# A recurrent block on one core: the tail's products, its last norm and its gating rewritten

## The chip, the cores and the metric

One Trainium2 chip, one of its cores. The metric is the device time of one execution in microseconds. TensorE (PE) multiplies, VectorE (DVE), ScalarE (ACT) and GpSimd (POOL) work elementwise, SyncE (SP) starts transfers. Everything is fp32.

## What is computed

x is (8 batches, 512 steps, 128). A recurrence runs over the 512 steps, its output is added to x and normed, and a gated feed-forward part follows, added and normed again:

```python
u = x @ Wi.T + bi;  sp = x @ Ws.T + bs
state = tanh(state @ A.T + u_t @ B.T) + sp_t     # 512 times, one after the other
y_t = state @ C.T
x1 = layernorm(x + y @ Wo.T + bo)                # eps 1e-5, no scale or shift
h = silu(x1 @ wg.T) * (x1 @ wu.T)                # 128 -> 384
out = layernorm(x1 + h @ wd.T)                   # 384 -> 128
```

## The kernel before

Columns are (step, batch) pairs. A block is 16 steps, 128 columns (BLK); there are 32 blocks, and LAST is 31. The kernel keeps h, the tanh alone, and folds all that the state adds into products with x. In each step TensorE multiplies the 8 columns of h by A into a bank that already holds the block's input part, and ScalarE takes the tanh. In the gaps while the tanh runs, TensorE does the other products of neighbouring blocks: a hand-written list in `period` says which product goes behind which step. The first norm's sum of block k is made in period k+1 (`mix_h`), its transposed norm gives gate and up, and the down products of block k run in period k+2. The second norm is DVE's, with a root by Newton steps. Periods 3 to 30 are a loop, the last period and the tail are written out (lines 535 to 636).

A matrix product by `mm` (L361) is cut into four column tiles of 32; each is two pairs of a weight load and a matmul in the instruction stream, as the fp32 product needs two passes, so `mm` makes eight such pairs. `mm_rows` (L391) does the same for the first rows only.

The last block can't wait for two more periods, so it is split. The first EARLY = 72 of its columns (steps 0 to 8) get their sum, mean and variance within the last period: `mix(1)` takes three `mm_rows`, DVE takes the statistics, POOL raises variance plus eps to the power of -1/2 (`power`, L285), TensorE spreads the root over 128 partitions (`spread_roots`), and DVE multiplies it into the transposed sum `last_sum_T`. The remaining LATE = 56 columns come after the last tanh. Their sum is made twice, by rows (`late_sum`) for the square sum and transposed for gate and up. The mean is zero by construction, as the weights are centred at the head (`without_mean`, L761), so a square sum is enough (`square_sums`, L332, ScalarE; an extra column holds the square root of D times eps, which puts eps into the sum). Gate and up of the late columns are made from the sum without its root (`late_raw`, six products), copied by ScalarE (`raw`), and DVE multiplies the root in later: gate and up each in one operation over the three tiles, their product, then one tanh, then `hid_last` tile by tile. The root also scales the transposed sum (x1_T) that goes into the last sum `last_down` as the residual. Behind the late products TensorE does the down products of block 30, the spread of the late root and four warm-up products, then the residual and the 3 down products of block 31. Two square sums on ScalarE, two powers on POOL and two multiplies on DVE end blocks 30 and 31, with a store each.

Each engine runs its own list in order. Semaphores join them. In the last period (L561 on) TensorE's list per step is: 5 turn_x1 and the constant part of last_sum_T, 6 its x part and mix(1), 7 gate, 8 gate and mix(1), 9 mix(1) and last_sum_T early, 10 and 11 up and the first part of late_sum, 12 late_sum, eps_column and residual of block 30, 13 the spread root, 14 a warm-up product, 15 gate of the early columns.

## Time and profile before

| | us |
|---|---|
| median of 3 runs | 294.86 (294.68 to 295.83) |
| the profiled execution's own time | 294.92 |
| its span, first to last instruction | 293.2 |
| end of the last tanh, from the span's start | 284.3 |
| start of the last y | 290.9 |
| granted TensorE clock, mean | 0.998 |

| engine | busy us | share of the span |
|---|---|---|
| PE | 262.1 | 89% |
| DVE | 185.8 | 63% |
| ACT | 109.9 | 37% |
| POOL | 14.5 | 5% |

Times in the trace count from the span's start. A timeline row gives start, duration, engine, line, and what it writes and reads; rows of one kind that follow each other are merged (xN, with the duration from the first start to the last end). What stands in brackets is how long the engine was idle before it and what released it. Ends of matmuls are modelled. A line can be that of a helper, so L365 is every `mm`.

### The profile page before, as it was taken

To read this page: it belongs to the slowest core of one execution; us is meant where nothing else is said; L and a number is where in the kernel's file an instruction comes from. 1 tells how busy PE (TensorE), PEld (TensorE's weight loads), DVE (VectorE), ACT (ScalarE), POOL (GpSimd) and SP (SyncE) were. 2 spreads that over 40 slices of the span, in tenths; PEclk is the share of its full clock that TensorE was granted. 3 is DMA by queue.
4 is the path that set the end of the run, shared out by engine and by line. 5 is a ranking of instruction groups with operands and counts; after the bars stand their busy time and mean duration, and the time that the engine had idled before them with its cause. 6 is when DMAs were issued, how large, how long until landed. Compare 5 with 4: busy or idle time off the path is not lost.

```text
span 293.2 us, 20945 instructions
## 1 busy us (share of the span) xinstructions
PE 262.1 (89%) x8724; PEld 129.1 (44%) x8724; DVE 185.8 (63%) x841; ACT 109.9 (37%) x615; POOL 14.5 (5%) x51
## 2 busy tenths in 40 slices
PE   8888999999989999999999999999998999999994
PEld 5344444444434444444444444444444444443463
DVE  2356666676666666666667666667666667666542
ACT  2333333333343433334343333334333333334342
POOL 2000000000000000000000000000000000000021
PEclk9999999999999999999999999999999999999999
DMA  2310000240000000000000000000000000000000
GB/s 74 101 40 7 11 13 11 55 178 0 9 9 9 9 9 0 9 9 9 9 9 2 7 9 9 9 9 9 0 9 9 9 9 9 0 9 9 11 13 20
DMA packets 6355, 5.44 MB, mean 19 GB/s; under 512 B 705, under 2 KB 5954, under 8 KB 6210
## 3 DMA queue, kind: packets, MB, share of 16 engines
q1 hardware_dynamic: 5906, 4.98, 5.5%
q8 instruction: 14, 0.23, 0.3%
q10 hardware_dynamic: 432, 0.20, 0.2%
q14 instruction: 3, 0.02, 0.0%
HBM read 3.08 MB, written 2.10 MB: 18 GB/s over the span
## 4 chain that ended last, share of the span: by engine, by line
PE 59%; ACT 28%; issue 11%; POOLq 0%; POOL 0%; DVE 0%; DVEq 0%
ACT h L307 28%; PE pre_odd L365 26%; PE pre_even L365 25%; PE gate_ps L365 5%; PE warm_ps L365 1%; PE down_ps L365 1%; PE up_ps L365 1%; PE mix_even L395 0%; POOLq L58 0%; PE mix_odd L395 0%; POOL root L286 0%; PE mix_even L365 0%; ACT squares L334 0%; DVE y L831 0%; DVEq L830 0%
## 5 line engine op out<-in xcount | busy, mean ns | idle before, releaser
L307 ACT ACTIVATE h<-pre_odd 128x8 f32<-128x8 f32 x260 | 46.1, 177 | 87.9 <-PE pre_odd L365 87.9
L307 ACT ACTIVATE h<-pre_even 128x8 f32<-128x8 f32 x251 | 44.5, 177 | 85.4 <-PE pre_even L365 85.4
L365 PE MATMUL pre_odd<-h,wc 128*32 128x8 f32 x2080 | 64.7, 187 | 12.9 <-ACT h L307 0.2
L365 PEld LDWEIGHTS pre_odd<-h,wc 128*32 128x32 f32 x2080 | 41.1, 108 | 78.4 <-ACT h L307 76.0
L365 PE MATMUL pre_even<-h,wc 128*32 128x8 f32 x2008 | 62.6, 187 | 12.5
L365 PEld LDWEIGHTS pre_even<-h,wc 128*32 128x32 f32 x2008 | 39.7, 108 | 77.2 <-ACT h L307 75.6
L365 PE MATMUL up_ps<-x_T,wgu 128*32 128x128 f32 (+1 forms) x768 | 38.2, 273 | 0.0
L365 PE MATMUL down_ps<-wd,hid 128*32 128x128 f32 x744 | 37.4, 275 | 0.0
L365 PE MATMUL gate_ps<-x_T,wgu 128*32 128x128 f32 (+1 forms) x768 | 30.4, 272 | 0.5 <-issue 0.5
L729 DVE SCALAR_TENSOR_TENSOR gt<-th,gate_ps 128x384 f32<-128x384 f32 x31 | 17.2, 555 | 17.6 <-ACT th L312 17.6
L312 ACT ACTIVATE th<-gate_ps 128x128 f32<-128x128 f32 x93 | 25.3, 272 | 0.0
L264 POOL COPY x_blk<-x_sb 128x136 f32 (+1 forms) x31 | 9.5, 308 | 253.3 <-PE mix_odd L365 126.2
L690 DVE SCALAR_TENSOR_TENSOR rs<-rs 128x2 f32<-128x2 f32 x118 | 18.9, 160 | 4.3 <-DVE rs L685 0.3
L685 DVE TENSOR_TENSOR rs<-rs 128x1 f32<-128x1 f32 x118 | 18.8, 159 | 4.1
L365 PEld LDWEIGHTS gate_ps<-x_T,wgu 128*32 128x32 f32 x768 | 17.5, 112 | 0.7 <-issue 0.7
L735 DVE TENSOR_TENSOR hid<-gt,up_ps 128x384 f32<-128x384 f32 x31 | 17.2, 554 | 1.0
L365 PEld LDWEIGHTS up_ps<-x_T,wgu 128*32 128x32 f32 x768 | 16.0, 113 | 0.0
L365 PEld LDWEIGHTS down_ps<-wd,hid 128*32 128x32 f32 x744 | 15.5, 113 | 0.0
L678 DVE SCALAR_TENSOR_TENSOR rs<-rs 128x1 f32<-128x1 f32 x59 | 13.0, 220 | 2.1
L661 DVE BATCH_NORM_AGGREGATE mv<-stats 128x2 f32<-128x6 f32 x59 | 10.7, 182 | 5.6
L365 PE MATMUL pre_odd<-x_blk,prev_x_T 128*32 128x128 f32 x256 | 13.2, 279 | 0.0
L655 DVE BATCH_NORM_STATS2 stats<-mix_odd 128x6 f32<-128x128 f32 x15 | 4.5, 299 | 13.5 <-PE mix_odd L365 13.5
(151 smaller groups left out, 262.6 us busy)
## 6 DMA issues: line engine op xcount, KB each, us to landing
out<-y SPq DMA_DIRECT2D x32, 64.0 KB, 1.6
x_sb<-x_t SPq DMA_DIRECT2D x1, 1536.0 KB, 6.7
wgu_int<-w_gate_up SPq DMA_DIRECT2D x1, 384.0 KB, 3.1
x_sb<-x_t SPq DMA_DIRECT2D x1, 256.0 KB, 2.9
wd_int<-w_down SPq DMA_DIRECT2D x1, 192.0 KB, 2.4
wc<-w_chain SPq DMA_DIRECT2D x2, 64.0 KB, 2.4
wo<-w_out SPq DMA_DIRECT2D x1, 128.0 KB
x_sb<-x_t SPq DMA_DIRECT2D x1, 128.0 KB, 2.5
```

The costliest lines, as they stand in the source:

```text
L264: nc.gpsimd.tensor_copy(x_blk[:, parity, :], x_sb[:, bass.ds(k * BLK - BATCH, BATCH + BLK)]).then_inc(x_blk_ready, 1)
L307: nc.scalar.activation(h[:, parity, i * BATCH:(i + 1) * BATCH], z(k, i, parity), TANH).then_inc(h_ready, 1)
L312: nc.scalar.activation(th[:, j, :], gate_ps[:, j * BLK:(j + 1) * BLK], TANH, scale=0.5).then_inc(th_ready, 1)
L365: last = nc.tensor.matmul(out[c:c + COLS, :], lhsT[:, c:c + COLS], rhs, start=start, stop=stop, skip_group_check=True)
L655: return signal(nc.vector.bn_stats(stats[:, n, :], v))
L661: return signal(nc.vector.bn_aggr(mv[:, n, :], stats[:, n, :]))
L678: signal(nc.vector.scalar_tensor_tensor(out=t, in0=r, scalar=nh, in1=r, op0=ALU.mult, op1=ALU.mult))
L685: return signal(nc.vector.tensor_tensor(t, rs[:, n, 2:3], r, ALU.mult))
L690: return signal(nc.vector.scalar_tensor_tensor(out=root_pair(n), in0=t.to_broadcast([BLK, 2]), scalar=1.5, in1=root_pair(n), op0=ALU.add, ...
L729: return signal(nc.vector.scalar_tensor_tensor(out=gt[:], in0=th[:], scalar=1.0, in1=tiles(gate_ps), op0=ALU.add, op1=ALU.mult))
L735: nc.vector.tensor_tensor(hid[:], gt[:], tiles(up_ps), ALU.mult).then_inc(hid_ready, 1)
```

## The change

1. EARLY becomes 64, LATE 64.
2. `mm_halves`: a product in two column tiles of 64, so four pairs of load and matmul in place of eight. The tail's products after the last tanh use it, those of the early gate and the late sum apart.
3. The early columns' variance no longer comes from a sum by rows (`mix(1)`, three `mm_rows`, goes): DVE squares the transposed sum, and TensorE multiplies the squares by a column of 1/D, which gives the mean of squares per row.
4. late_sum's first 32 rows (steps 8 to 11) and last_sum_T up to step 14 are finished within the last period; only the last 32 rows and the last 8 columns wait for the last tanh.
5. The late columns of the last sum keep their sum without its root. A norm doesn't change when its input is scaled, so what is put beside it is divided by the root in effect: the down input carries gate times up with one root, not two, and eps is scaled for those rows (`last_eps`, through an identity shifted by 64 columns).
6. Gate and up of the late columns are separate: ScalarE copies the gate part while TensorE does up; DVE multiplies both without the root first, then goes tile by tile, with three tanhs.
7. Block 30's down products move behind the spread of the late root, its norm from ScalarE (square sum) to DVE (bn_stats), its residual to step 14. The warm-up products of the tail and of step 14 go, and so does block 30's eps column.
8. At the head the centring uses a column sum and one fused operation; POOL makes a second identity and two more constants.

```diff
-EARLY = 72
+EARLY = 64
 LATE = BLK - EARLY
-TAIL_WARM = 4
...
+            power(2, EARLY, early_var[:])
+            pool.wait_ge(squares_ready, 1)
+            power(3, LATE, square_sum[0:LATE, 0, :])
+            pool.wait_ge(var_ready, 4)
+            power(4, BLK, mean_var[:, 2, 1:2])
+            pool.wait_ge(squares_ready, 2)
+            power(5, BLK, square_sum[:, 1, :])
...
-            act.wait_ge(raw_ready, 1)
-            nc.scalar.activation(raw[:], late_raw.rearrange("p (j n) -> p j n", j=2 * HT),
+            act.wait_ge(late_gate_ready, 1)
+            nc.scalar.activation(raw_gate[:], late_gate.rearrange("p (j n) -> p j n", j=HT),
                                  COPY).then_inc(raw_copied, 1)
-
-            act.wait_ge(down_ready, LAST)
-            square_sums(1, BLK, down_ps[:, 0:D + 1])
-
-            act.wait_ge(scaled_ready, 1)
-            nc.scalar.activation(th_late[:], scaled[:, 0:HT, :], TANH, scale=0.5).then_inc(th_ready, 1)
+            for j in range(HT):
+                act.wait_ge(gate_scaled, j + 1)
+                nc.scalar.activation(th_late[:, j, :], gate_late[:, j, :], TANH, scale=0.5).then_inc(th_ready, 1)
...
+            def mm_halves(out, lhsT, rhs, start, stop):
+
+                for c in range(0, D, D // 2):
+                    last = nc.tensor.matmul(out[c:c + D // 2, :], lhsT[:, c:c + D // 2], rhs,
                                             start=start, stop=stop, skip_group_check=True)
                 return last
...
-                    mm_rows(mix(1), early_h, WoC_T[:], EARLY, start=False, stop=True).then_inc(mix_ready, 1)
...
+                    pe.wait_ge(early_squares_ready, 1)
+                    mm_rows(early_mean, early_squares, mean_col[:], EARLY, start=True,
+                            stop=True).then_inc(early_mean_ready, 1)
...
-                    pe.wait_ge(y_ready, LAST)
-                    eps_column(down_ps)
-                    residual(LAST - 1)
...
-                    keep_warm(WARM)
+                    residual(LAST - 1)
+                    mm_rows(late_sum[:, 0:D], late_h, WoC_T[:], COLS, start=False, stop=True)
                 if i == 15:
+                    mm(last_sum_T[:, EARLY:done], WoC_T[:], h[:, 1, EARLY:done], start=False, stop=True)
...
-            mm_rows(late_sum[:, 0:D], late_h, WoC_T[:], LATE, start=False, stop=True).then_inc(mix_ready, 1)
-            mm(last_sum_T[:, EARLY:BLK], WoC_T[:], late_h, start=False, stop=True).then_inc(sum_T_ready, 1)
+            mm_rows(late_sum[:, 0:D], late_h, WoC_T[:], LATE, start=False, stop=True,
+                    first=COLS).then_inc(mix_ready, 1)
+            mm(last_sum_T[:, done:BLK], WoC_T[:], h[:, 1, done:BLK], start=False,
+               stop=True).then_inc(sum_T_ready, 1)
...
             pe.wait_ge(sum_T_copied, 1)
-            for n, weights in enumerate(gate_w + up_w):
-                last = late(n, weights)
-            last.then_inc(raw_ready, 1)
             for j in range(HT):
-                down(LAST - 1, j)
+                last = late(late_gate, gate_w[j], j)
+            last.then_inc(late_gate_ready, 1)
+            pe.wait_ge(squares_ready, 1)
+            for j in range(HT):
+                last = late(late_up, up_w[j], j)
+            last.then_inc(up_ready, 1)
             pe.wait_ge(root_ready, 4)
-            spread_roots(late_roots, 3, LATE).then_inc(roots_spread, 1)
-            for _ in range(TAIL_WARM):
-                keep_warm(384)
...
+            spread_roots(late_roots, 3, LATE, mm_halves).then_inc(roots_spread, 1)
+            pe.wait_ge(last_eps_ready, 1)
+            mm_halves(last_down[:, D:D + 1], late_last, last_eps[:], start=True, stop=True)
+            mm_halves(last_down[:, 0:D], x1_last, ident, start=True, stop=False)
             for j in range(HT):
+                last = mm_halves(down_ps[:, 0:D], hid[:, j, :], wd[:, j * D:(j + 1) * D],
+                                 start=False, stop=(j == HT - 1))
...
+            def without_mean(v, total, before):
+                dve.wait_ge(dve_step, before)
+                return nc.vector.scalar_tensor_tensor(out=v, in0=total.to_broadcast(list(v.shape)),
+                                                      scalar=-1.0 / D, in1=v, op0=ALU.mult, op1=ALU.add)
...
+            nc.vector.tensor_tensor(early_squares[:], sum_T[:], sum_T[:], ALU.mult).then_inc(early_squares_ready, 1)
+            dve.wait_ge(early_mean_ready, 1)
+            nc.vector.tensor_scalar(early_var[:], early_mean, EPS, None, ALU.add).then_inc(var_ready, 1)
...
+            dve.wait_ge(root_ready, 4)
+            nc.vector.scalar_tensor_tensor(out=last_eps[0:LATE, :], in0=square_sum[0:LATE, 0, :],
+                                           scalar=EPS_COLUMN, in1=root[0:LATE, 3:4], op0=ALU.mult,
+                                           op1=ALU.mult).then_inc(last_eps_ready, 1)
...
+            both = signal(nc.vector.tensor_tensor(raw_both[:], raw_gate[:], late_up.rearrange(
+                "p (j n) -> p j n", j=HT), ALU.mult))
             dve.wait_ge(roots_spread, 2)
...
             for j in range(HT):
+                nc.vector.tensor_tensor(gate_late[:, j, :], raw_gate[:, j, :], late_roots,
+                                        ALU.mult).then_inc(gate_scaled, 1)
...
+            first, second = both_scaled(0), both_scaled(1)
+            hid_late(0, first)
+            third = both_scaled(2)
+            hid_late(1, second)
+            hid_late(2, third)
+
+            dve.wait_ge(down_ready, LAST)
+            last_stats(2, BLK, down_ps[:, 0:D])
             dve.wait_ge(y_stored[0], 16 * (NBLK // 2 - 1))
+            nc.vector.nop(nofuse=True)
             times_root(y[:, 0, :], down_ps[:, 0:D], 4).then_inc(y_ready, 1)
```

## Rows read from the trace of the kernel before

**Rows 1.** Page, parts 1 and 4: engines, and the chain that ended last.
```profile
PE 262.1 (89%) x8724; PEld 129.1 (44%) x8724; DVE 185.8 (63%) x841; ACT 109.9 (37%) x615; POOL 14.5 (5%) x51
...
PE 59%; ACT 28%; issue 11%; POOLq 0%; POOL 0%; DVE 0%; DVEq 0%
```

**Rows 2.** Timeline (start us, us, engine, line, what): tanhs of steps 12 to 15.
```profile
282.46 0.18 ACT L307 ACTIVATE h<-pre_odd 128x8 f32<-128x8 f32 x1 [0.20 <-PE pre_odd L365]
...
283.05 0.18 ACT L307 ACTIVATE h<-pre_odd 128x8 f32<-128x8 f32 x1 [0.41 <-PE pre_odd L365]
...
283.60 0.18 ACT L307 ACTIVATE h<-pre_odd 128x8 f32<-128x8 f32 x1 [0.37 <-PE pre_odd L365]
...
284.14 0.18 ACT L307 ACTIVATE h<-pre_odd 128x8 f32<-128x8 f32 x1 [0.37 <-PE pre_odd L365]
```

**Rows 3.** The same timeline after the last tanh, TensorE.
```profile
285.23 0.40 PE L365 MATMUL pre_odd<-sum_T,wgu 128*32 128x56 f32 x14
...
285.92 0.60 PE L365 MATMUL pre_odd<-sum_T,wgu 128*32 128x56 f32 x33 [0.29 <-issue]
...
286.41 0.82 PE L365 MATMUL down_ps<-wd,hid 128*32 128x128 f32 x21
...
288.62 0.43 PE L365 MATMUL warm_ps<-ident,x_T 128*32 128x128 f32 x8 [0.60 <-DVE x_T L880]
...
288.86 0.84 PE L365 MATMUL warm_ps<-wd,hid_last 128*32 128x128 f32 x24
```

**Rows 4.** The same timeline after the last tanh, the other engines.
```profile
284.96 0.22 DVE L858 COPY sum_T<-pre_even 128x56 f32<-128x56 f32 x1 [1.02 <-PE pre_even L365]
...
285.27 0.54 POOL L286 TENSOR_TENSOR root<-square_sum,minus_half 56x1 f32<-56x1 f32 x1 [3.07 <-ACT squares L334]
...
286.61 0.45 ACT L345 ACTIVATE raw<-pre_odd 128x336 f32<-128x336 f32 x1 [1.42 <-PE pre_odd L365]
...
287.44 0.33 DVE L871 TENSOR_TENSOR scaled<-raw,mix_odd 128x168 f32<-128x168 f32 x1 [1.56 <-PE mix_odd L365]
...
288.48 0.46 DVE L885 SCALAR_TENSOR_TENSOR hid_last<-th_late,gate_up 128x56 f32<-128x56 f32 x3
...
289.77 0.28 ACT L334 ACTIVATE squares<-warm_ps 128x129 f32<-128x129 f32 x1 [1.63 <-PE warm_ps L365]
...
290.21 0.55 POOL L286 TENSOR_TENSOR root<-square_sum,minus_half 128x1 f32<-128x1 f32 x1 [1.95 <-ACT squares L334]
...
290.86 0.29 DVE L831 TENSOR_TENSOR y<-warm_ps,root 128x128 f32<-128x128 f32 x1 [1.72 <-POOL root L286]
```

**Rows 5.** Groups by form (shapes xcount, busy us, mean ns): products and weight loads.
```profile
L365 PE MATMUL pre_odd<-sum_T,wgu 128*32 128x56 f32 x48 | 1.0, 216 | 0.3 <-issue 0.3
...
L365 PE MATMUL down_ps<-wd,hid 128*32 128x128 f32 x24 | 0.9, 273 | 0.0
...
L395 PEld LDWEIGHTS mix_odd<-mix_x_T,x_blk 128*32 128x32 f32 x4 | 0.2, 110 | 0.0
...
L395 PEld LDWEIGHTS mix_odd<-mix_x_T,x_blk 128*8 128x8 f32 x2 | 0.2, 91 | 0.0
```

**Rows 6.** Timeline: the weight loads that open step 13's slot behind the chain's own.
```profile
282.76 0.15 PEld L365 LDWEIGHTS mix_odd<-ident,root 128*32 128x32 f32 x8
```

**Rows 7.** Windows (busy us and count per engine, granted clock, DMA): the last active one.
```profile
290.00:291.00 1.00, 0.00 (x0) 0.00 (x0) 0.14 (x1) 0.14 (x2) 0.55 (x1) 1.00 0.22 66
```

**Rows 8.** Instructions on y (count: min/median/max ns): the store's issue.
```profile
L218 SPq DMA_DIRECT2D out<-y x4: 332/337/343, 273.8 to 291.2; - x4
```

**Rows 9.** Timeline of the head: POOL waits for x, DVE for the product with Wo.
```profile
4.18 0.29 POOL L261 COPY x_blk<-x_sb 128x128 f32<-128x128 f32 x1 [2.11 <-DMA x_sb<-x_t]
...
9.88 0.29 DVE L773 COPY WoC_T<-gate_ps 128x128 f32<-128x128 f32 x1 [2.13 <-PE gate_ps L365]
```

**Rows 10.** Timeline at 27 us: TensorE's stall and the tanh behind it.
```profile
27.73 0.31 PE L365 MATMUL gate_ps<-x_T,wgu 128*32 128x128 f32 x3 [0.46 <-issue]
...
28.28 0.18 ACT L307 ACTIVATE h<-pre_even 128x8 f32<-128x8 f32 x1 [0.99 <-PE pre_even L365]
```

More of the change, by code:

```diff
@@ L112, in post_ln_recurrent_block @@
         mean_var = sb("mean_var", [BLK, 3, 2])
-        square_sum = sb("square_sum", [BLK, 3, 1])
-        squares = sb("squares", [BLK, 3, D + 1])
+        early_squares, early_var = sb("early_squares", [D, EARLY]), sb("early_var", [EARLY, 1])
+        mean_col = sb("mean_col", [D, 1])
+        square_sum = sb("square_sum", [BLK, 2, 1])
+        squares = sb("squares", [BLK, 2, D + 1])
         root = sb("root", [BLK, 6])
-        mean_stats = sb("mean_stats", [D, 2, 6])
-        mean_of = sb("mean_of", [D, 2, 2])
-        wd_mean = sb("wd_mean", [D, HT])
-        sum_T = sb("sum_T", [D, BLK])
-        raw = sb("raw", [D, 2 * HT, LATE])
-        scaled = sb("scaled", [D, 2 * HT, LATE])
+        wo_sum, bo_sum, wd_sum = sb("wo_sum", [D, 1]), sb("bo_sum", [1, 1]), sb("wd_sum", [D, HT])
+        sum_T = sb("sum_T", [D, EARLY])
+        x1_last = sb("x1_last", [D, BLK])
+        last_eps = sb("last_eps", [BLK, 1])
+        raw_gate, raw_both = sb("raw_gate", [D, HT, LATE]), sb("raw_both", [D, HT, LATE])
+        gate_late, both_late = sb("gate_late", [D, HT, LATE]), sb("both_late", [D, HT, LATE])
         th_late = sb("th_late", [D, HT, LATE])
-        gate_up = sb("gate_up", [D, HT, LATE])
         gt_early = sb("gt_early", [D, HT, EARLY])
@@ L389, in keep_warm, with mm_rows @@
                 mm(warm_ps[:, 0:columns], warm[:, 0:128], warm[:, 0:columns], start=True, stop=True)
-            def mm_rows(out, lhsT, rhs, rows, start, stop):
-                for c in range(0, rows, COLS):
+            def mm_rows(out, lhsT, rhs, rows, start, stop, first=0):
+                for c in range(first, rows, COLS):
                     d = min(c + COLS, rows)
                     last = nc.tensor.matmul(out[c:d, :], lhsT[:, c:d], rhs,
+                                            start=start, stop=stop, skip_group_check=True)
+                return last
+            def mm_halves(out, lhsT, rhs, start, stop):
+                for c in range(0, D, D // 2):
+                    last = nc.tensor.matmul(out[c:c + D // 2, :], lhsT[:, c:c + D // 2], rhs,
                                             start=start, stop=stop, skip_group_check=True)
@@ L435, in down @@
                 pe.wait_ge(hid_ready, k + 1)
[L436 removed]
+                if isinstance(k, int) and k == 0 and j == 0:
                     pe.wait_ge(weights_ready, 2)
@@ L540, in _, with early, late, spread_roots @@
             x_last = x_blk[:, 1, BATCH:BATCH + BLK]
+            late_x = x_last[:, EARLY:BLK]
             early_h, late_h = h[:, 1, 0:EARLY], h[:, 1, EARLY:BLK]
-            def early(out, weights, j):
-                return mm(out[:, j * BLK:j * BLK + EARLY], weights, x1_T[:, 0:EARLY], start=True, stop=True)
-            def late(n, weights):
-                return mm(late_raw[:, n * LATE:(n + 1) * LATE], weights, sum_T[:, EARLY:BLK],
-                          start=True, stop=True)
-            def spread_roots(out, n, rows):
-                return mm(out, root[:, n:n + 1].to_broadcast([BLK, D]), ident[:, 0:rows], start=True, stop=True)
-            def eps_column(out):
-                return mm(out[:, D:D + 1], row0[:], out_bias[:, D:D + 1], start=True, stop=True)
+            done = BLK - BATCH
+            def early(out, weights, j, product):
+                return product(out[:, j * BLK:j * BLK + EARLY], weights, x1_last[:, 0:EARLY],
+                               start=True, stop=True)
+            def late(out, weights, j):
+                return mm_halves(out[:, j * LATE:(j + 1) * LATE], weights, x1_last[:, EARLY:BLK],
+                                 start=True, stop=True)
+            def spread_roots(out, n, rows, product):
+                return product(out, root[:, n:n + 1].to_broadcast([BLK, D]), ident[:, 0:rows],
+                               start=True, stop=True)
             gate_w = [wgu[:, j * D:(j + 1) * D] for j in range(HT)]
@@ L627, in _ @@
+            last.then_inc(down_ready, 1)
             for j in range(HT):
                 pe.wait_ge(hid_ready, LAST + 2 + j)
-                last = mm(last_down[:, 0:D], hid_last[:, j, :], wd[:, j * D:(j + 1) * D],
-                          start=False, stop=(j == HT - 1))
+                last = mm_halves(last_down[:, 0:D], hid_last[:, j, :], wd[:, j * D:(j + 1) * D],
+                                 start=False, stop=(j == HT - 1))
             last.then_inc(down_ready, 1)
@@ L831, in times_root @@
                 return nc.vector.tensor_tensor(dst, v, root[:, n:n + 1].to_broadcast([BLK, D]), ALU.mult)
-            def by_tiles(roots, tiles, columns):
-                return roots.rearrange("p (j n) -> p j n", j=1).to_broadcast([D, tiles, columns])
             dve.wait_ge(mix_ready, LAST)
```

116 lines of the change are left out of this document (53 added, 63 removed).

## The prediction, made blind

> **What bounds the kernel now.** I read the page first, then the timeline of the last period, then of what follows it. The page puts the recurrence, a product with A and a tanh by turns, on the chain that ended last: TensorE 59%, ScalarE 28%, 11% "issue" [rows 1]. The 512 tanhs run at one pitch, 0.545 us (284.14 after 283.60), whatever other products TensorE carries in between, since those fit into the gap while the tanh runs [rows 2]. So work inside the periods is hidden as long as a slot is not overfilled, and what counts is what follows the last tanh, which ends at 284.14 + 0.18 = 284.32. The last y starts at 290.86 and the span ends at 293.2. The tail is thus 6.54 us of dependent work and then 2.34 us of y and its store; the change touches the 6.54.
>
> **The tail as it is** [rows 3, 4], in the order of what ends last: the last chunk of the late sum is ready for DVE at 284.96; the copy sum_T lands and TensorE starts the 48 late products at 285.23; their last result reaches ScalarE at 286.61; raw is copied by 287.06, but DVE starts on it at 287.44 only, because the spread roots stand in TensorE's queue behind 48 late and 24 down products; the last hid_last ends at 288.94; the 8 + 24 products of the last sum, which began at 288.62, end at 289.70; square, power and y follow at 289.77, 290.21 and 290.86. TensorE also has a hole of 0.29 us in the late products that the profile calls issue.
>
> **How a product is paid for.** A fp32 product of 128 rows is eight instructions here, two per column tile of 32. Rows 5 give 273 ns for 128 moving columns and 216 for 56: (273-216)/72 = 0.8 ns per column over about 0.17 us of latency. The rate: 33 of 56 columns in 0.60 us is (600-216)/32 = 12 ns each, so 96 ns for eight; 24 of 128 columns in 0.84 us is (840-273)/23 = 25 ns each, so 197 ns for eight [rows 3, 5]. A tile takes 2 x 128 x 0.8 = 205 ns, 2 x 56 x 0.8 = 90 ns: the rate is set by moving columns, not by the count of instructions, and the four tiles run side by side. With two tiles of 64 I take the same: 2 x 64 x 0.8 = about 103 ns for 64 moving columns and about 205 for 128. Halving the count alone so gives nothing; the rows don't show a tile of 64. Bounds: at best the issue of eight instructions was a limit and a product gains 30 ns; at worst the two halves don't run side by side and each product costs double. I take neither, because the four tiles of 32 overlap fully. A weight load takes 91 ns for 8 columns and 110 for 32 [rows 5], 0.8 ns per column, so 64 columns make it 110 + 26: 0.03 us each time TensorE resumes after a wait.
>
> The Trainium skill, TensorEngine Tiling (Array Packing), Key Properties, says that changing the tiling mode drains TensorE, which speaks against the change. The only switch on the path comes after the last sum_T product, where a drain would wait until about 284.76; the three early up products would still be done at 285.1, when the late ones may start. By that rule the sum stays the same here; no row shows two modes.
>
> **The sum, part by part.** Times are in the clock of this profiled execution.
> a) *Chain.* One step is late: the tanh that should start at 283.00 starts at 283.05, after 20 products in its slot; eps_column and residual leave that slot: -0.05 [rows 2]. New in the chain's queue are a wait for early_squares at i = 10 and a wait for root 3 at i = 13. Step 13's slot opens at 282.76 [rows 6], so that of step 8 five pitches earlier, at 280.03, and that of step 10 at 281.12. early_h ends at step 7 now, so sum_T's early products go at i = 8; their result is there by 280.4, DVE copies and squares (0.2 each, as the copy of 56 columns [rows 4]) by about 280.85, and TensorE arrives at the wait after eight up products at 281.3: 0.45 of cover. Then four mean products, one small DVE add and the power (0.54 [rows 4]): 281.6 + 0.2 + 0.07 + 0.54 = 282.4 against an arrival at 282.76. Price 0; each 0.1 us beyond the cover delays the chain, and all that is queued behind, by 0.1. Step 15 gains 8 products of 56 columns (90 ns) and its gate products shrink from 72 to 64 columns (3 x 13 = 40 ns): they end at about 284.31, when the last tanh lets TensorE go on. Price 0.
> b) *Last chunk of the sum.* Only 2 row products and 8 of 8 columns wait for the last tanh. On the fullest tile that is 205 + 13 ns in place of 205 + 90: -0.08, less 0.02 of crowding from step 15: with a) DVE's copy starts at 284.85 in place of 284.96. -0.11.
> c) *Gate products only.* The copy takes 0.22, TensorE starts at 285.12, 3 x 103 ns + 0.17 latency + 0.03 weight load + 0.05 semaphore: ScalarE starts raw_gate at about 285.70. From copy to copy that was 286.61 - 284.96 = 1.65 and is 0.85: -0.80, of which 0.29 is the hole. The hole moves: some 32 instructions fewer stand ahead, so at the same place in the code it falls into the down products, which have slack.
> d) *Copy and roots.* ScalarE's copy takes 192 elements, between 0.28 (129) and 0.45 (336) [rows 4]: 0.28 + 63 x 0.0008 = 0.33, so 286.03. The root is ready at 285.27 + 0.54 = 285.81 as before [rows 4], since the squares before it start behind the early tanh as now; spread at about 286.15; late up is done at 285.97; last_eps on DVE takes 0.22, as the copy of 56 columns, from 285.90. DVE starts "both" at 286.12. Copy to DVE start was 287.44 - 286.61 = 0.83, is 0.42: -0.41.
> e) *Gating.* Before, 287.44 to 288.94 = 1.50. The three hid_last of 56 columns follow at (0.46 - 0.21)/2 = 0.13, and DVE takes (0.33 - 0.22)/112 = 0.001 us more per column [rows 4], so both (192 columns) occupies it 0.27; then come nine operations of 64 columns at 0.13: three gate_late, two both_late, hid_late 0, both_late 2, hid_late 1 and 2. ScalarE's three tanhs (0.18 + 56 x 0.0008 = 0.23 [rows 2, 4]) start at 286.66, 286.79, 286.92 and hide behind DVE. 0.27 + 9 x 0.13 + last duration 0.21 - 0.13 + 0.11 for a dependence and the nops = 1.63: hid_last ends at 287.75. +0.13.
> f) *Last sum.* TensorE has done x1 and all 12 down products of the block before by about 287.15 (286.17 + 4 x 0.205 + latency), and tiles 0 and 1 of the last sum by 287.8: only the third remains, 0.06 + 0.205 + 0.17 + 0.03 + 0.06 = 0.52 from hid_last to ScalarE, where it was 289.77 - 288.94 = 0.83: -0.31. The removed warm products cost nothing: the granted clock is 1.00 in every stretch up to 291, and by this sum TensorE rests under 0.5 us at a time [rows 7].
> g) *POOL.* The block before is now normed on DVE after hid_last: two operations of at most 0.29 each, as y's multiply of the same 128 columns [rows 4], then the power from 288.26 to 288.81; the last power wants to start at 288.71 and waits: +0.09. y 4 and its store go first and end before y 5; the two stores are 0.6 us apart, a store issues in 0.34 [rows 8]. Price 0.
> h) *Head.* POOL does one affine_select and two memsets more, into 2.11 us in which it waits for x. After centring Wo and bo DVE sits idle 2.13 us until the product with Wo; a column reduce and one fused op replace stats, aggregate and subtract. Nothing of it is late: 0. Bounds from rows: 0 to 0.3 on engines with 2 us of slack [rows 9].
>
> Sum: -0.11 - 0.80 - 0.41 + 0.13 - 0.31 + 0.09 = -1.41. The profiled execution took 294.92 us (span 293.2 and 1.72 around it), the median of the runs is 294.86. 294.92 - 1.41 = **293.5 us**. What is late next is DVE's gating chain, not TensorE.
>
> **Rivals.**
> 1. *Half tiles don't overlap.* If two tiles of 64 run one after the other, products cost double: early up 0.62 (to 285.3), late gate 0.62, late up 0.62, spread 0.2, x1 0.41, three down 1.23, three last 1.23: late gate starts at 285.25, late up ends at 286.5, both starts at 286.75, the down products end at 288.4 and the last ones at 289.85 with latency, against 289.70 before: +0.15, **295.1 us**, slower. Were each load of 64 columns (53 ns) exposed as well, some 50 of them in series would make it 297.7. It decides from about 50 ns per half instruction (I take 26) on, since about 1.4 us of gain stand against some 55 half instructions in series. For it: no row has such a tile; against it: four tiles overlap now [rows 3]. A part of it (loads of 64 columns not hidden, nops dearer) gives 293.8 to 294.5.
> 2. *The stalls move.* TensorE stalls twice with the releaser "issue", 0.46 us at 27.3, where the chain loses 0.6 (tanh idle 0.99, not 0.37), and 0.29 in the tail [rows 10]. What they wait for isn't in the rows; the places of both in the code move a little with the change. If the first stall vanishes: **292.9 us**. If the second lands on the gate products instead: 293.8.
> 3. *The chain waits.* The mean by squares has 0.36 of cover at i = 13; two DVE operations more than I count (0.4) would use it up, and whatever is beyond delays the chain one to one. Twice that, 0.8, costs 0.4: **293.9 us**.
> 4. *It doesn't do what it says*: the tail is ruled by POOL and ScalarE latencies that stay (0.36 + 0.08 + 0.55 + 0.10). Those are in the sum already, so this can hold only if c) and d) are hidden; they are on the path, by the waits.
>
> **How the numbers follow.** Forecast (293.2 to 293.8) 0.52; first stall gone 0.12; costs partly higher (293.8 to 294.5, with rival 3) 0.29; rival 1 0.07. The range 292.8 to 294.5 leaves out rival 1 and the far ends. About 0.5% is what a measurement can tell here: 1.47 us, so the line is 293.39, just below the forecast. Faster: somewhat over half of the forecast's case and the second: 0.29 + 0.12 = 0.41. Slower means over 296.3, rival 1 with its loads exposed: 0.03. The rest is 0.56.
>
> **What would show it.** After: raw_gate's copy starts at 285.7 (c), both at 286.1 (d), hid_last ends at 287.75 with TensorE idle before it (e), the last square at 288.3 (f), the last power straight behind another (g), y at 289.45. 12 half products of 64 columns should span about 0.5 us with latency; 0.8 or more means rival 1. A tanh pitch over 0.56 at steps 10 to 14 means rival 3; a chain start-to-end other than 279.4 means rival 2.

## The result, and the profile after

| | before | after |
|---|---|---|
| median us | 294.75 (294.48 to 295.83, 6 runs) | 292.95 (292.79 to 293.16, 6 runs) |
| ratio | | 0.9936, 95% interval 0.992 to 0.9952 |
| the profiled execution, its span | 294.92, 293.2 | 292.86, 291.1 |
| last tanh starts | 284.14 | 283.43 |
| last y starts, from there | 6.72 us | 5.37 us |

Faster by 0.64% by the ratio, and by 1.8 us between the medians; 293.5 was forecast, just on the other side of the 0.5% line (the faster side had 0.41). The page of the kernel after, its span, engines, chain and instruction queue:

```profile
span 291.1 us, 20738 instructions
...
PE 260.9 (90%) x8618; PEld 127.5 (44%) x8618; DVE 185.9 (64%) x844; ACT 109.5 (38%) x615; POOL 14.5 (5%) x54
...
q8 instruction: 14, 0.23, 0.3%
...
PE 59%; ACT 28%; issue 11%; DVE 1%; POOL 0%; POOLq 0%; DVEq 0%
```

It answers to [rows 1]: the chain has the same shares. The tail is in the timeline of the kernel after, which answers to [rows 2 to 4]:

```profile
283.43 0.18 ACT L326 ACTIVATE h<-pre_odd 128x8 f32<-128x8 f32 x1 [0.37 <-PE pre_odd L381]
...
284.04 0.57 PE L418 MATMUL up_ps<-x_last,wgu 128*64 128x64 f32 x12
...
284.20 0.22 DVE L884 COPY x_last<-pre_even 128x64 f32<-128x64 f32 x1 [0.97 <-PE pre_even L381]
...
284.48 0.57 PE L418 MATMUL pre_odd<-x_last,wgu 128*64 128x64 f32 x12
...
284.55 0.54 POOL L298 TENSOR_TENSOR root<-square_sum,minus_half 64x1 f32<-64x1 f32 x1 [2.80 <-ACT squares L353]
...
285.09 0.33 ACT L364 ACTIVATE raw_gate<-pre_odd 128x192 f32<-128x192 f32 x1 [0.62 <-PE pre_odd L418]
...
285.22 0.29 PE L418 MATMUL mix_odd<-idents,root 128*64 128x64 f32 x4
...
285.52 0.35 DVE L904 TENSOR_TENSOR raw_both<-raw_gate,mix_even 128x192 f32<-128x192 f32 x1 [0.25 <-ACT raw_gate L364]
...
285.71 0.82 PE L418 MATMUL down_ps<-wd,hid 128*64 128x128 f32 x12
...
285.79 0.47 DVE L908 TENSOR_TENSOR gate_late<-raw_gate,mix_odd 128x64 f32<-128x64 f32 x3
...
286.04 0.55 ACT L368 ACTIVATE th_late<-gate_late 128x64 f32<-128x64 f32 x3 [0.62 <-DVE gate_late L908]
...
286.50 0.23 DVE L920 SCALAR_TENSOR_TENSOR hid_last<-th_late,both_late 128x64 f32<-128x64 f32 x1
...
286.78 0.92 PE L418 MATMUL warm_ps<-wd,hid_last 128*64 128x128 f32 x12 [0.25 <-DVE hid_last L920]
...
286.78 0.41 DVE L920 SCALAR_TENSOR_TENSOR hid_last<-th_late,both_late 128x64 f32<-128x64 f32 x2
...
287.71 0.55 POOL L298 TENSOR_TENSOR root<-mean_var,minus_half 128x1 f32<-128x1 f32 x1 [2.62 <-DVE mean_var L852]
...
287.75 0.28 ACT L353 ACTIVATE squares<-warm_ps 128x129 f32<-128x129 f32 x1 [1.17 <-PE warm_ps L418]
...
288.22 0.55 POOL L298 TENSOR_TENSOR root<-square_sum,minus_half 128x1 f32<-128x1 f32 x1
...
288.80 0.29 DVE L857 TENSOR_TENSOR y<-warm_ps,root 128x128 f32<-128x128 f32 x1 [0.23 <-POOL root L298]
```

L418 is `mm_halves`, tiles of 64. No row of TensorE in this tail has a hole with "issue". DVE works from 285.52 to 287.19 without a pause, TensorE waits for it (286.78 is the first of the last sum's down products), and the last power follows its square as closely as before (it starts at 288.22, and ScalarE is done with the sum at 288.12). Against [rows 2 to 4], counted from the start of the last tanh so that the recurrence drops out:

| stretch | before | after | difference | forecast |
|---|---|---|---|---|
| last tanh to copy of the sum (b) | 0.82 | 0.77 | -0.05 | -0.06 |
| copy to ScalarE's raw copy (c) | 1.65 | 0.89 | -0.76 | -0.80 |
| raw copy to DVE's first late operation (d) | 0.83 | 0.43 | -0.40 | -0.41 |
| that to the end of hid_last (e) | 1.50 | 1.67 | +0.17 | +0.13 |
| to the last square (f) | 0.83 | 0.56 | -0.27 | -0.31 |
| square to y (g) | 1.09 | 1.05 | -0.04 | +0.09 |
| sum | 6.72 | 5.37 | -1.35 | -1.36 |

The other 0.71 us came from ahead of the last tanh, where the forecast had 0.05: the first tanh starts 0.13 us earlier than before (4.56 for 4.69), and from the first tanh to the last it is 278.87 us in place of 279.45. Two things were open: why the tail gains (products, order, gating, hole), and whether the recurrence's 0.7 belongs to the change.

### The profile page after: what moved, and what is told of

It reads as the page before. It is cut to its first block, busy times and chain, and to the rows that moved or that the text cites. A ratio compares the mean times of both kernels' runs of the same rounds, so it can differ in the third digit from the quotient of the medians.

```text
span 291.1 us, 20738 instructions
## 1 busy us (share of the span) xinstructions
PE 260.9 (90%) x8618; PEld 127.5 (44%) x8618; DVE 185.9 (64%) x844; ACT 109.5 (38%) x615; POOL 14.5 (5%) x54
## 2 busy tenths in 40 slices
DMA packets 6355, 5.44 MB, mean 19 GB/s; under 512 B 705, under 2 KB 5954, under 8 KB 6210
## 4 chain that ended last, share of the span: by engine, by line
PE 59%; ACT 28%; issue 11%; DVE 1%; POOL 0%; POOLq 0%; DVEq 0%
ACT h L326 28%; PE pre_odd L381 26%; PE pre_even L381 26%; PE gate_ps L381 5%; PE warm_ps L381 1%; PE up_ps L381 0%; PE down_ps L381 0%; PE mix_even L411 0%; POOL root L298 0%; POOLq L57 0%; PE mix_even L381 0%; PE up_ps L418 0%; PE pre_odd L418 0%; DVE both_late L913 0%; DVE gate_late L908 0%
## 5 line engine op out<-in xcount | busy, mean ns | idle before, releaser
L381 PE MATMUL up_ps<-x_T,wgu 128*32 128x128 f32 x744 | 37.7, 274 | 0.0
L381 PE MATMUL down_ps<-wd,hid 128*32 128x128 f32 x720 | 36.5, 274 | 0.0
L381 PE MATMUL gate_ps<-x_T,wgu 128*32 128x128 f32 x744 | 29.5, 274 | 0.0
L381 PEld LDWEIGHTS up_ps<-x_T,wgu 128*32 128x32 f32 x744 | 15.2, 113 | 0.0
L381 PEld LDWEIGHTS down_ps<-wd,hid 128*32 128x32 f32 x720 | 14.8, 113 | 0.0
```

Of the source, the lines that this page charges most:

```text
L381: last = nc.tensor.matmul(out[c:c + COLS, :], lhsT[:, c:c + COLS], rhs, start=start, stop=stop, skip_group_check=True)
```

## The experiments

Each time below is a ratio to runs of the kernel before on the same chip, whose medians were 295.08, 294.82 and 295.25 in the three groups; "tail" is the time from the start of the last tanh to the start of the last y in the profile, which chance in the recurrence doesn't touch.

| run | ratio (95%) | last tanh | tail |
|---|---|---|---|
| before_again | 1.0002 (0.9993 to 1.0012) | 283.38 | 7.06 |
| after_again | 0.9937 (0.9922 to 0.9953) | 282.91 | 5.38 |
| waits_back | 0.9939 (0.9922 to 0.9956) | 284.05 | 5.38 |
| tiles_of_32 | 0.9966 (0.9954 to 0.9979) | 283.87 | 5.70 |
| down_first | 0.9960 (0.9945 to 0.9975) | 283.93 | 5.80 |
| gating_whole | 0.9944 (0.9925 to 0.9963) | 283.70 | 5.36 |
| sums_after_tanh | 0.9939 (0.9915 to 0.9963) | 283.69 | 5.44 |
| more_code | 0.9976 (0.9963 to 0.9989) | 283.96 | 6.18 |
| before_down_later | 0.9984 (0.9975 to 0.9993) | 283.46 | 6.17 |
| before_halves | 0.9970 (0.9959 to 0.9981) | 283.26 | 5.97 |
| unscaled_both | 0.9934 (0.9910 to 0.9958) | 283.55 | 5.21 |
| unscaled_tiles | 0.9945 (0.9931 to 0.9958) | 284.06 | 5.30 |

The ratios and the tails put the kernels in nearly the same order; differences of 0.1% among the ratios are within their intervals, so the verdicts below go by the tails, each of one profiled execution. That execution can be well below its kernel's median, by 0.6 us in before_again and by 1.0 us in after_again.

**before_again** and **after_again**: both kernels unchanged.

> The kernel before, unchanged, profiled once more. Theory A (the stalls of TensorE belong to the place in its code): the stall of about 0.46 us near 27.3 with a tanh idle of 0.99, and the 0.29 us hole in the late products, stand at the same places, the last tanh starts near 284.1. Theory B (chance of one execution): one or both are gone or elsewhere, and the last tanh can start near 283.5.

> The changed kernel, unchanged, profiled once more. Theory A (its tail is free of the hole, since the place in the code falls where nothing waits; the stalls within the recurrence come by chance): y starts 5.37 us after the last tanh starts, within 0.03, while the last tanh may start anywhere from 283.4 to 284.1. Rival (the tail of the first profile was a lucky one too): 5.6 or more.

Timeline of the kernel before, run again: the tanh of step 13, the last tanh, the late products, y.

```profile
282.29 0.18 ACT L307 ACTIVATE h<-pre_odd 128x8 f32<-128x8 f32 x1 [0.66 <-PE pre_odd L365]
...
283.38 0.18 ACT L307 ACTIVATE h<-pre_odd 128x8 f32<-128x8 f32 x1 [0.37 <-PE pre_odd L365]
...
285.50 0.60 PE L365 MATMUL pre_odd<-sum_T,wgu 128*32 128x56 f32 x33 [0.63 <-issue]
...
290.44 0.29 DVE L831 TENSOR_TENSOR y<-warm_ps,root 128x128 f32<-128x128 f32 x1 [1.72 <-POOL root L286]
```

The stall of [rows 10] is gone, so theory A falls as it was put: it is not there in every execution. But the hole in the late products stands at the very same instruction (33 products behind it, as in [rows 3]) and is 0.63 this time, and the tail is longer than before by just that: 7.06 - 6.72 = 0.63 - 0.29. A second one, 0.29 us, delays step 13's tanh (idle 0.66). Places are fixed, sizes are not. The changed kernel's tail repeats to 0.01 us.

**waits_back**: the change also drops two waits in block 0's down products, which the list of its points leaves out; here they are back.

```diff
-                if isinstance(k, int) and k == 0 and j == 0:
+                if isinstance(k, int) and k == 0:
                     pe.wait_ge(weights_ready, 2)
```

> The changed kernel with the two waits that it took out of block 0's down products (j = 1 and 2) put back, so that TensorE's code up to 27.3 us is the one of before. Theory A (place in TensorE's code): the stall of 0.5 us is back, tanh idle 0.99 near 28 us, time 292.95 + 0.6 = 293.5 us. Theory B (the waits have nothing to do with it): 292.95 within 0.2, last tanh at 283.4.

ScalarE's timeline near 28 us of this run, and its last tanh:

```profile
27.83 0.18 ACT L326 ACTIVATE h<-pre_even 128x8 f32<-128x8 f32 x1 [0.55 <-PE pre_even L381]
...
284.05 0.18 ACT L326 ACTIVATE h<-pre_odd 128x8 f32<-128x8 f32 x1 [0.37 <-PE pre_odd L381]
```

The stall is back, smaller (tanh idle 0.55, not 0.99), and the ratio can't tell it from none. The trace's transfers of TensorE's code say more (start and length of each as the trace has them). The page counts 14 of them on q8, 0.23 MB, so 16 KB each; the fifth starts at 25.12, 24.73, 24.93, 24.61 and 24.59 in the five executions with those two waits (before, before_again, before_down_later, before_halves, waits_back), and between 23.91 and 24.41 in the nine without them. On average that is 0.64 us, a little over a pitch of the recurrence. Of the five, three have the stall (0.62, 0.63 and 0.18 us of a tanh's pitch); of the nine, none. So the stall of 0 to 0.6 us at this place goes with the two waits; the kernel after with the waits put back is one execution of the five, the other four are of the kernel before or close to it. The recurrence as a whole is not shorter for it: from the first tanh to the last the five take 278.97 us on average (278.53 to 279.45), the nine 278.96 (278.25 to 279.32). A part of what comes back is in the loop: in five of the ten executions of the changed kernel and its variants, and in none of the four of the kernel before and its variants, one tanh there is 0.14 to 0.17 us late, within 0.5 us of the start of one of these transfers. Why the transfer starts a step earlier was not tried; that two instructions bring its trigger ahead of a wait for a tanh is an argument, not shown.

The Trainium skill, Runtime: NRT & Kernel Launch, Instruction fetch mechanics, says that code comes in blocks of 16 KiB, 256 instructions, over a queue of the engine's own. The traces agree with the block (14 transfers, 0.23 MB), and with the spacing: the hole at step 12 and the one in the late products of before_again lie about 256 instructions apart in TensorE's list.

**more_code**: 36 tiny products, 72 instructions, ahead of the tail.

```diff
                 if i == 9:
                     up(0)
+                    keep_warm(BATCH)
+                    keep_warm(BATCH)
...
+                    for _ in range(3):
+                        keep_warm(BATCH)
```

(and two each in steps 13 and 14.)

> The changed kernel with 36 tiny products (8 columns) in steps 9 and 12 to 14 of the last period, 72 TensorE instructions. Theory A (the hole belongs to a place in TensorE's code, about 134 instructions behind step 15, and costs when what stands there is urgent): a hole of 0.2 to 0.6 us with releaser issue in the last of the late gate products, y at 5.55 to 5.95 us after the last tanh starts. Rival (the hole comes with crowded products, wherever they stand): no hole, 5.37.

```profile
285.01 0.50 PE L418 MATMUL pre_odd<-x_last,wgu 128*64 128x64 f32 x9
...
286.06 0.27 PE L418 MATMUL pre_odd<-x_last,wgu 128*64 128x64 f32 x2 [0.55 <-issue]
...
290.14 0.29 DVE L865 TENSOR_TENSOR y<-warm_ps,root 128x128 f32<-128x128 f32 x1 [0.22 <-POOL root L298]
```

The late gate products (12) stop after nine and go on after 0.55 us of idle time. In the kernel before, the hole stands 24 + 48 + 30 = 102 instructions behind step 15's products (the sums, early up, 15 late products with their loads), and the change takes some 32 away ahead of it, so the place moves to 134; 134 - 72 = 62 is 4 and 16 for the sums, 24 for early up and 18, nine products with their loads. From the first of the nine to the next one it is 1.05 us where 9 x 0.026 = 0.23 is due: 0.8 lost, and the tail is 6.18 - 5.38 = 0.80 longer. The listed idle time, measured between modelled ends, understates a hole by some 0.2.

The transfers also tell how long a hole gets. The eight that could be measured start to start (three near 27 us, two in the late products of the kernel before, and one each in before_down_later, tiles_of_32 and here) all end 1.2 to 1.4 us behind the end of the 16 KB transfer that was listed last before them, 2.3 to 2.9 us behind its start. In the first profile these are 284.62 and 285.92, in before_again 284.09 and 285.50. In the changed kernel that transfer ends at 283.97 and TensorE comes to the place, the ninth of block 30's 12 down products, at about 286.2, and there is no hole at all: the pairs of half products start 0.11 us apart throughout. So a hole is as long as TensorE is ahead of its code; that the transfer holds just the instructions it stops at is an argument from the counts and these times.

**tiles_of_32**

```diff
-                for c in range(0, D, D // 2):
-                    last = nc.tensor.matmul(out[c:c + D // 2, :], lhsT[:, c:c + D // 2], rhs,
+                for c in range(0, D, COLS):
+                    last = nc.tensor.matmul(out[c:c + COLS, :], lhsT[:, c:c + COLS], rhs,
```

> The changed kernel with the tail's products in four column tiles of 32 again (twice the instructions, all else as changed). Theory A (a product is paid for by its moving columns): same within 0.1, 292.85 to 293.05, 24 instructions of 64 columns span 0.50 to 0.57 us as the 12 do. Rival (the count of instructions counts): each product 0.03 us dearer, some five of them in series on the path, 293.1 to 293.3. Rival (half tiles cost more than quarter tiles): faster than 292.8.

```profile
283.87 0.18 ACT L326 ACTIVATE h<-pre_odd 128x8 f32<-128x8 f32 x1 [0.37 <-PE pre_odd L381]
...
284.92 0.54 PE L418 MATMUL pre_odd<-x_last,wgu 128*32 128x64 f32 x24
...
285.80 0.37 PE L418 MATMUL mix_even<-x_last,wgu 128*32 128x64 f32 x12 [0.19 <-issue]
...
286.29 0.35 DVE L904 TENSOR_TENSOR raw_both<-raw_gate,mix_even 128x192 f32<-128x192 f32 x1 [0.56 <-PE mix_even L418]
...
289.57 0.29 DVE L857 TENSOR_TENSOR y<-warm_ps,root 128x128 f32<-128x128 f32 x1 [0.22 <-POOL root L298]
```

Up to the raw copy the tail is the same to 0.01 us: the late gate products start 1.05 us behind the last tanh in both kernels, and 24 small instructions take 0.54 where 12 large ones take 0.57. Once they run, a product of 64 columns takes 0.117 us in two tiles and 0.112 in four, start to start. So at 64 columns twice the instructions cost nothing. Yet the tail is 0.32 longer, and all of it is the hole, which stands after 20 + 48 + 48 + 18 = 134 instructions, in the late up products. Here fewer instructions pay through where the code's edge falls. The groups by form of the kernel after give a weight load of 64 columns:

```profile
L418 PEld LDWEIGHTS down_ps<-wd,hid 128*64 128x64 f32 x12 | 0.7, 137 | 0.0
```

137 ns, where 110 + 26 was worked out from [rows 5]. On the drain: the early up products start 0.61 us behind the last tanh with tiles of 64 (284.04) and 0.32 with tiles of 32, so the switch does wait for what runs (the products before it end at 284.07 and 284.10, as modelled), as the Trainium skill's TensorEngine Tiling (Array Packing), Key Properties, has it; the late products wait for DVE's copy until 1.05 anyway, and it costs nothing here.

**down_first**: the block with block 30's down products moved.

```diff
+            for j in range(HT):
+                last = mm_halves(down_ps[:, 0:D], hid[:, j, :], wd[:, j * D:(j + 1) * D],
+                                 start=False, stop=(j == HT - 1))
+            last.then_inc(down_ready, 1)
             pe.wait_ge(root_ready, 4)
             spread_roots(late_roots, 3, LATE, mm_halves).then_inc(roots_spread, 1)
```

> The changed kernel with block 30's three down products ahead of the late root's spread again, behind the late up products. Theory A (the spread ends the wait for gate_late): the spread's result is 3 x 0.205 us later, DVE's gate_late starts 0.4 later and the time is 293.3 to 293.4. Rival (the order is hidden behind ScalarE's copy and DVE's product without the root): 292.95 within 0.1.

```profile
286.38 0.28 PE L418 MATMUL mix_odd<-idents,root 128*64 128x64 f32 x4
...
286.71 0.48 DVE L908 TENSOR_TENSOR gate_late<-raw_gate,mix_odd 128x64 f32<-128x64 f32 x3 [0.33 <-PE mix_odd L418]
...
289.73 0.29 DVE L857 TENSOR_TENSOR y<-warm_ps,root 128x128 f32<-128x128 f32 x1 [0.22 <-POOL root L298]
```

DVE now idles 0.33 for the spread root, and the tail is 0.42 longer: theory A, term d.

**before_down_later**: the same order alone, put into the kernel before.

```diff
-            for j in range(HT):
-                down(LAST - 1, j)
             pe.wait_ge(root_ready, 4)
             spread_roots(late_roots, 3, LATE).then_inc(roots_spread, 1)
+            for j in range(HT):
+                down(LAST - 1, j)
```

(On ScalarE the late tanh goes ahead of block 30's square sum.)

> The kernel before with one part alone: block 30's down products behind the spread of the late root (and its square sum behind the late tanh on ScalarE). Theory A (the spread ends the wait for the late gating): scaled starts 0.05 us after raw in place of 0.38, y starts 6.4 us after the last tanh starts (6.72 before, given a hole of 0.29; plus whatever the hole is longer), time -0.3. Rival (TensorE's down products then end the last sum instead): 6.7.

```profile
284.55 1.07 PE L365 MATMUL pre_odd<-sum_T,wgu 128*32 128x56 f32 x47
...
286.20 0.33 DVE L871 TENSOR_TENSOR scaled<-raw,mix_odd 128x168 f32<-128x168 f32 x1 [1.00 <-ACT raw L345]
...
289.63 0.29 DVE L831 TENSOR_TENSOR y<-warm_ps,root 128x128 f32<-128x128 f32 x1 [1.37 <-POOL root L286]
```

47 late products in 1.07 us without a listed hole; at 12 ns each they would take 0.55 + 0.21 = 0.76, so it is 0.3 here. The raw copy starts 2.25 us behind the last tanh (2.47 in [rows 4]), DVE follows at once, and 6.72 - 0.22 - 0.33 = 6.17 is what the tail is. Theory A.

**before_halves**: that, and the early up, late and spread products in two tiles, without step 14's warm-up product.

```diff
-                return mm(late_raw[:, n * LATE:(n + 1) * LATE], weights, sum_T[:, EARLY:BLK],
+                return mm_halves(late_raw[:, n * LATE:(n + 1) * LATE], weights, sum_T[:, EARLY:BLK],
```

> The kernel before with that order, its early up, late and spread products in two column tiles, and step 14's warm-up product gone: no more than 44 TensorE instructions fewer ahead of the raw copy. Theory A (the hole belongs to a place about 102 instructions behind step 15's products and costs start to start about 0.5 us, not the 0.29 listed; it now falls into block 30's down products, which nobody waits for soon): raw is copied 0.5 us earlier, y starts 5.85 to 6.0 us after the last tanh starts, 0.75 to 0.9 less than before, without the separate gate products and without the finer gating. Rival (what the change gained there is from copying the gate alone): 6.3 or more.

```profile
284.35 0.91 PE L402 MATMUL pre_odd<-sum_T,wgu 128*64 128x56 f32 x24
...
285.31 0.45 ACT L345 ACTIVATE raw<-pre_odd 128x336 f32<-128x336 f32 x1 [1.00 <-PE pre_odd L402]
...
289.23 0.29 DVE L836 TENSOR_TENSOR y<-warm_ps,root 128x128 f32<-128x128 f32 x1 [1.37 <-POOL root L286]
```

Raw is copied 2.05 us behind the last tanh, 0.42 earlier than in the kernel before, the tail is 5.97. Order and fewer instructions alone give 0.75 of the 1.35 us: 0.33 is the order, as above, and the rest is that the late products have no hole. They aren't faster by themselves, on the contrary: once they run, a half-tile product of 56 columns takes 0.117 us, no less than one of 64 columns, where four tiles take 0.098. With 72 columns (early up) it takes 0.125, so in tiles of 64 the price stops falling with the moving columns somewhere between 72 and 56. The ratio agrees: 0.30% of 295 is 0.9 us.

**sums_after_tanh** takes change 4 back: `first=COLS` and the two products of steps 14 and 15 go, `last_sum_T[:, EARLY:BLK]` takes all of `late_h` after the last tanh.

```diff
-                    mm(last_sum_T[:, EARLY:done], WoC_T[:], h[:, 1, EARLY:done], start=False, stop=True)
...
-            mm(last_sum_T[:, done:BLK], WoC_T[:], h[:, 1, done:BLK], start=False,
+            mm(last_sum_T[:, EARLY:BLK], WoC_T[:], late_h, start=False,
```

> The changed kernel with the late sums' products all behind the last tanh again, as before. Theory A (term b of the prediction: the fullest column tile has 205 + 102 ns to do in place of 205 + 13): the copy of the sum starts 0.86 us after the last tanh starts in place of 0.77, y at 5.45 in place of 5.37. Rival (the early part costs as much in the last slot as it saves): 5.37 within 0.02.

```profile
284.52 0.22 DVE L881 COPY x_last<-pre_even 128x64 f32<-128x64 f32 x1 [1.03 <-PE pre_even L381]
...
289.13 0.29 DVE L854 TENSOR_TENSOR y<-warm_ps,root 128x128 f32<-128x128 f32 x1 [0.22 <-POOL root L298]
```

The copy starts 0.83 us behind the last tanh in place of 0.77, and the tail is 5.44: +0.06, near term b's 0.08. The early part is worth 0.02% of the time.

**gating_whole**

```diff
+            nc.vector.tensor_tensor(gate_late[:], raw_gate[:], by_tiles, ALU.mult).then_inc(gate_scaled, 1)
+            dve.wait_ge(dve_step, both)
+            scaled = signal(nc.vector.tensor_tensor(both_late[:], raw_both[:], by_tiles, ALU.mult))
```

> The changed kernel with the late gating over all three tiles in one operation each (gate times root, tanh, both times root), the product without the root still first. Theory A (the gating chain is bound by VectorE, each operation costs about 0.06 us besides its columns): from both's start to the end of hid_last 1.55 us where it is 1.67, y starts 5.25 us after the last tanh starts in place of 5.37. Rival (going by tiles lets the tanh overlap and is what shortens this stage): 1.85 us or more, y at 5.55.

```profile
286.84 0.50 DVE L916 SCALAR_TENSOR_TENSOR hid_last<-th_late,both_late 128x64 f32<-128x64 f32 x3 [0.16 <-ACT th_late L367]
...
287.12 0.88 PE L417 MATMUL warm_ps<-wd,hid_last 128*64 128x128 f32 x12 [0.31 <-DVE hid_last L916]
...
289.06 0.29 DVE L856 TENSOR_TENSOR y<-warm_ps,root 128x128 f32<-128x128 f32 x1 [0.34 <-POOL root L298]
```

Half right. DVE ends 1.55 us after both's start, as theory A has it, in place of 1.67. But the tail is 5.36, no better: the last three down products run from 287.12 for 0.88 us, one behind the other, and their first can't start before the first hid_last. So e shrinks by 0.12 and f grows from 0.56 to 0.70. By tiles hid_last 0 comes early and 2 late; in one piece it is the reverse. Neither the forecast nor the rival had that the two even out.

**unscaled_both** and **unscaled_tiles** look for a better version. Gate times up keeps no root, the residual's late columns are divided by the root, and eps takes its square; so three multiplies become one.

```diff
+            nc.vector.tensor_tensor(root[0:LATE, 6:7], square_sum[0:LATE, 0, :], root[0:LATE, 3:4],
+                                    ALU.mult).then_inc(last_eps_ready, 1)
...
+            nc.vector.tensor_tensor(x1_last[:, EARLY:BLK], x1_last[:, EARLY:BLK], late_spread,
+                                    ALU.mult).then_inc(x1T_copied, 1)
```

> The changed kernel with one step more of its own idea: gate times up of the late columns carries no root at all, the residual's late columns are divided by the root instead (one operation of 64 columns in place of three) and eps is scaled by the root squared; gating in one operation over the tiles. Theory A (VectorE's operations bound the stage): hid_last ends 3.4 us after the last tanh starts in place of 3.76, y at 4.9 in place of 5.37, time 0.45 us less than the changed kernel. Rival (TensorE's queue, with one more spread and the down products ahead, ends it): y at 5.2 or more.

```profile
286.31 0.38 PE L418 MATMUL warm_ps<-last_eps,idents 128*64 128x1 f32 x3
...
286.81 0.88 PE L418 MATMUL warm_ps<-wd,hid_last 128*64 128x128 f32 x12
...
288.76 0.29 DVE L860 TENSOR_TENSOR y<-warm_ps,root 128x128 f32<-128x128 f32 x1 [0.35 <-POOL root L299]
```

> The changed kernel with gate times up left without any root, as in unscaled_both, and the gating by tiles again. Theory A (after the gating the three last down products at 0.205 us each end the stage, so what counts is when the first hid_last is there, and the last one must not be later than 0.4 behind it): y starts 5.0 to 5.1 us after the last tanh starts in place of 5.37 (5.21 with whole operations), 0.3 us less time than the changed kernel, about 0.1%. Rival (more operations on VectorE give it back): 5.2 or more.

```profile
286.72 0.22 DVE L923 TENSOR_TENSOR x_last<-x_last,warm_ps 128x64 f32<-128x64 f32 x1
...
287.44 0.85 PE L419 MATMUL warm_ps<-wd,hid_last 128*64 128x128 f32 x12
...
289.36 0.29 DVE L861 TENSOR_TENSOR y<-warm_ps,root 128x128 f32<-128x128 f32 x1 [0.31 <-POOL root L299]
```

Both tails, 5.21 and 5.30, are shorter than 5.38 but not by the 0.3 to 0.45 expected: the rivals. From the first down product of the last sum to y it is about 2.0 us each time (288.76 - 286.81 = 1.95, 289.36 - 287.44 = 1.92, 288.80 - 286.78 = 2.02 in the kernel after), so what counts is mainly that start. In unscaled_tiles the divided residual is the fifth late operation on DVE, at 286.72, and TensorE needs it first. In time neither can be told from the changed kernel: 0.16 us is 0.05%.

## Why the prediction was right, and where it missed

The tail came out as worked, term by term in the table: -1.35 for -1.36. Shown by taking the part away or adding it alone: d (down_first +0.42, before_down_later -0.33), b (+0.06), and that half the instructions neither gain nor cost at 64 columns (tiles_of_32 up to the raw copy). The two covers of step a) held: in the profile after, every tanh of the last period starts 0.54 to 0.55 us behind the one before. Not tried alone: the gate copied apart in c, f (gating_whole moves it against e), g, the removed warm-up products of the tail, and the head's rewritten centring. The 0.09 of g was wrong: the two powers start 0.51 us apart and the last one hardly waits. The 103 ns that c took for a product of 64 columns are 117, and three of them make up the 0.04 us that c lacks.

The missed step is in c and in the second rival, as "of which 0.29 is the hole". The hole was mis-sized. Measured start to start it is 0.50 in the first profile (48 products from 285.23 would have ended at 286.02, and did at 286.52), 0.84 in the second, about 0.3 in before_down_later; in the changed kernel its place is reached later than the code, and it is not there. On the first profile that changed only what c was made of (0.5 for the hole and 0.3 for half the products). The second rival had priced a hole that lands on the gate products at 0.29 as well (293.8 us); more_code put one there, and it cost 0.80. With the second profile the tail's gain is larger, 7.06 - 5.38 = 1.68 us.

The likeliest case also took the 27 us stall as staying. Its going was the second rival, 292.9 us, with a chance of 0.12, and by the prediction's own sign, the time from the first tanh to the last, that is what the profiled pair shows: 278.87 us for 279.45, and at the stall a pitch of 0.55 for 1.16. Together with an earlier first tanh (0.13 us) it makes the 0.71 us ahead of the last one. That the first tanh came earlier is chance, as far as the runs show: it starts anywhere from 4.56 to 4.91 us in the 14 executions. The stall isn't chance alone, since three of five executions with the two waits have it and none of nine without. But the five and the nine take the same time over the whole recurrence, so no lasting gain there is shown, and that the median of 292.95 lies so near to 292.9 is in part luck. What is accounted for is the tail, 1.35 to 1.68 us, and 0.05 of step a); the timed medians differ by 1.8 to 1.9, and the remaining 0.1 to 0.5 us stays open.

The prediction had read the stalls as moving a little with the code, which is so, but not that both were of one kind, edges of code blocks whose place in the tail could be counted out instruction by instruction and whose length follows from the transfer. What is left open is what sets the start of a transfer. The chances, too, gave somewhat over half of the forecast's own case to the side below 293.39, though 293.5 and the middle of that case's range lie above it.

The rivals of half tiles that don't overlap, of a waiting chain and of a change without effect are out: 12 half products of 64 columns in 0.57 and 0.52 us, even pitches, a tail 1.35 shorter.

## What to carry to other kernels

In a hand-ordered tail read each stretch from one engine's start to the next one's, from an anchor behind the noisy part, and price products by moving columns; here that gave every term within 0.13 us, though at 56 columns two tiles had stopped getting cheaper. Count instructions for another reason: here, at fixed places in a dense queue, the code wasn't there in time. A wait marked "issue" on TensorE is worth counting out and moving to a place that TensorE reaches later, or where nothing urgent stands. When the last consumer works through tiles one by one, look at the first tile's readiness as well as the last one's: shortening the whole at the price of the first gained nothing here (a tail of 5.36 for 5.37 us).

## What was not expected of the hardware

- TensorE's code comes in transfers of 16 KB, and a hole of 0.2 to 0.8 us stands at a fixed count of instructions: twice behind the same late product in the kernel before, and where counting put it after shifts of 32 (tiles_of_32) and of 32 - 72 (more_code). It ends 1.2 to 1.4 us behind the end of the transfer before it, and is absent where TensorE comes later than that.
- With two waits fewer in the list one of these transfers starts earlier in all nine executions, 0.64 us on average.
- At 64 moving columns two tiles of 64 run nearly at the rate of four of 32 (0.117 and 0.112 us a product), at 56 they don't (0.117 and 0.098). A switch between them waits for the running products (early up starts 0.61 us behind the last tanh, 0.32 without a switch).
- Two powers on POOL follow at 0.51 us though each lasts 0.55 (287.71 and 288.22): the forecast's +0.09 for that queue wasn't there.
